# A recurrent, attention and feed-forward kernel: high and low state in one 128-column product, attention over a whole window, and feed-forward work on both sides of the candidate

## The chip, the cores and the metric

The kernel runs on one core of a Trainium2 chip. The metric is the time of one execution on the device in microseconds (us); lower is better. PE is the matmul engine, DVE the vector engine, ACT the scalar engine, POOL the general engine, SP the queue that issues the transfers.

## What is computed

Four layers over x of 64 sequences, 128 time steps and 512 features (cut from the reference):

```python
def step(h, xs):                       # GRU, scanned over 128 time steps
    z = sigmoid(xzt + h @ U_z + vz)
    r = sigmoid(xrt + h @ U_r + vr)
    hh = tanh(xht + r * h @ U + vh)
    return (1 - z) * h + z * hh
x = x + cumsum_blocks_of_512(gru(cond, x) @ W.T + bias)            # "attn"
ys = cond / sqrt(512)
e = (x * ys) @ weight * rsqrt((ys*ys) @ (weight*weight) + eps)     # "cond"
prev = e one time step earlier, zeros first
r = sigmoid((mu_r*e + (1-mu_r)*prev) @ W_r)                        # "gate"
k = (mu_k*e + (1-mu_k)*prev) @ W_k                                 # "key"
out = x + r * (square(relu(k)) @ W_v)                              # "value"
```

xzt, xrt and xht are the input x times W_z, W_r and W; vz, vr and vh are the condition's products.

## The kernel before

The features lie on the partitions in four tiles of 128 (KT = 4, index m for the result's tile, k for the one summed over); the free axis is time and batch. The 128 time steps are cut into 16 windows of 8 steps; a window of one tile is 512 columns (8 steps x 64 sequences). While the recurrence walks through window g step by step, the rest of the layers is computed for window q = g - 1, and at the window's end the input projections of window g + 1.

Every product is taken in parts so that it is exact enough: each operand is a high part (a rounded copy) and a low part (what is left), and high x high, low x high and high x low are summed. The wide products (hproj, cond, key, gate, value, rproj, zproj) are float32 with 512 columns: per tile pair three matmuls (`passes`, lines 426 to 428), 12 per result tile, 48 per product. The recurrent products are float16 with 64 columns: `step_product` (line 433) issues 16 high x high and 16 low x high matmuls alternately as soon as the high state is there (semaphore h_hi or rh_hi), waits for the low state (h_ready or rh_ready), and issues 16 high x low. r, z and the candidate c have each such a product per step, and so has the attention weight (`attend`), applied to the state of the step before; that keeps the states in `now_parts`, of one step. Only window 0's states are kept whole (`first_states`), and window 1 does their attention product at once, with 512 columns (`first_attn`).

The order on each engine is written out by hand, and each engine works in order. A step on PE is `reset_update` (r and z), `attend`, `candidate`; between the steps stand two or three tiles of the feed-forward. The step's chain on the other engines:

- after r: DVE `reset_pre` (line 1219, ps_r plus projection), ACT sigmoid, DVE `reset_state` (three operations: high part of r*h, r*h, low part)
- after z: DVE `update` (line 1219), ACT sigmoid, POOL `keep` (two operations, h - z*h)
- after c: DVE `candidate_pre` (line 1219), ACT tanh, DVE `blend` (lines 1247, 1250, 1251 and 1263: z*hh, high state, state, low state)

Between these DVE has the feed-forward's work: `take_...` moves a product out of PSUM, `mix_key` and `mix_gate` mix with the step before (each behind an ACT operation, `prev_key` or `prev_gate`), `lo_xs`, `lo_xk`, `lo_xr` and `lo_x` make low parts (each behind an ACT copy, `hi_...` or `split_x`). POOL has `square` (relu's square), `lo_kact` (its low part) and `residual`. ACT also has `relu` and `take_gate`.

Of the kernel before, what the change touches and what calls it, by code (L numbers as in the profile page):

```python
# [9 lines left out]
F16 = mybir.dt.float16  # L10
U32 = mybir.dt.uint32
ALU = mybir.AluOpType
# [34 lines left out]
def gru_ffn_kernel(nc, x, weights, small, bias_row, out):  # L47
    ctx = ExitStack()
    with ctx:
# [20 lines left out]
        now_parts = sb("now_parts", [P, 2, KT, B], F16)  # L70
        att = sb("att", [P, KT, N])
        first_states = att.rearrange("p k n -> p (k n)").bitcast(F16).rearrange("p (c k n) -> p c k n", c=2, k=KT)
# [10 lines left out]
        cond_sq = stages[0]  # L83

# [24 lines left out]
        ps_r, ps_z, ps_c = (psum("ps_" + n, [P, 2, KT, B])[:, 0] for n in "rzc")  # L109
# [24 lines left out]

        r_pre, z_pre, c_pre = sem("r_pre"), sem("z_pre"), sem("c_pre")
# [42 lines left out]

        def attended(g, s):

            return STEPS * (g - 1) + s + 1
# [85 lines left out]
        def _(sp):  # L267
# [3 lines left out]
            def load_res(g, m):  # L271
                sp.dma_start(x2[:, m], x[g][:, m]).then_inc(res_in[m], 16)

            def load_att(g, m):
                if isinstance(g, int) and g == 1:
                    sp.wait_ge(acc["attn"], KT)
                else:
                    sp.wait_ge(xs_done, tiles(g - 1, m))
                    sp.wait_ge(x2_done, tiles(g - 1, m))
                sp.dma_start(att[:, m], x[g][:, m]).then_inc(att_in[m], 16)  # L280

            def store_out(q, m):
                sp.wait_ge(out_ready, tiles(q, m))
                sp.dma_start(out[q][:, m], x2[:, m]).then_inc(out_stored[m], 16)
# [37 lines left out]

            def window(g, first=False):
                q = g - 1
                for m in range(KT):
                    load_att(g, m)
                if first:
                    load_weight("value")
                    store_split("gate")
                else:  # L330
                    for j in range(KT):
                        sp.wait_ge(acc["cond"], tiles(q, j))
                        load_split("gate", HOME["gate"], j)
                    for j in range(KT - 1):
                        sp.wait_ge(key_used, (KT - 1) * q + j + 1)
                        load_split("value", HOME["value"], j)
                    sp.wait_ge(acc["key"], tiles(q, KT - 1))
                    load_split("value", HOME["value"], KT - 1)

                def next_r(j):  # L340
                    sp.wait_ge(acc["gate"], tiles(q, j))
                    load_split("w_r", HOME["w_r"], j)

                def next_x(j):
                    sp.wait_ge(kact_ready, tiles(q, j))
                    load_raw(g + 1, j)

                def next_z(j):
# [3 lines left out]
                if first:  # L352
                    sp.wait_ge(split_stored["gate"], 16)
                next_r(0)
                next_r(1)
                next_x(0)
                next_x(1)
                next_r(2)
                next_x(2)
                next_x(3)  # L360
                if first:
                    store_split("value")
                next_r(3)
                if first:
                    sp.wait_ge(split_stored["value"], 16)
                next_z(0)
                next_z(1)
                next_z(2)
                store_out(q, 0)
                store_out(q, 1)  # L370
                next_z(3)
                store_out(q, 2)
                store_out(q, 3)
# [1403 lines left out]
```

## Time and profile before

| | us |
|---|---|
| median of 3 runs | 2020.42 (2018.18 to 2024.34) |
| the profiled execution | 2020.19 |
| its span, first to last instruction | 2018.2 |
| PE busy | 1986.7 (98%) |
| DVE busy | 1278.5 (63%) |
| ACT busy | 567.9 (28%) |
| POOL busy | 476.6 (24%) |

Busy time of PE counts overlapping matmuls once, and the end of a matmul is modelled, so how fast PE goes is read from the starts of its instructions. PE's granted clock is 0.998 of the full one over the span.

### The profile page before, as it was taken

The page shows a single profiled execution, that of the slowest core. Times are in us where ns is not written, and L with a number is a line of the kernel's source. Part 1 is how long each engine was busy: PE and PEld are TensorE (multiplying, and loading weights), DVE is VectorE, ACT ScalarE, POOL GpSimd, SP SyncE. Part 2 cuts the span into 40 slices and gives each one's busy share as a digit, 9 for nine tenths or more (in the row PEclk, how much of TensorE's full clock was granted, in tenths as well). Part 3 has the DMA queues.
Part 4 walks back from the last instruction along what each step waited for, and adds up shares of the span by engine and source line. Part 5 has one row for each costly group of instructions (what it writes and reads, how often), then busy time and mean ns, then how long its engine had stood idle before and what let it go on. Part 6 is the DMA issues. An engine that isn't in the chain of part 4 may idle for free.

```text
span 2018.2 us, 67589 instructions
## 1 busy us (share of the span) xinstructions
PE 1986.7 (98%) x29952; PEld 1748.7 (87%) x29952; DVE 1278.5 (63%) x2285; ACT 567.9 (28%) x1120; POOL 476.6 (24%) x454
## 2 busy tenths in 40 slices
PE   8999999999999999999999999999999999999999
PEld 8878888888888888888888888888888888888888
DVE  5777666565665757656666566656656566575765
ACT  3234133131321313223132231313313132131324
POOL 0112313122140321403214032231312214032142
PEclk9999999999999999999999999999999999999999
DMA  7222634435344352443434444253443534435332
GB/s 295 106 106 75 227 110 127 147 108 164 99 137 137 111 163 93 141 135 126 139 106 140 132 128 140 94 165 109 127 147 100 167 110 136 140 107 166 129 108 83
DMA packets 82763, 266.30 MB, mean 132 GB/s; under 512 B 9297, under 2 KB 10449, under 8 KB 80082
## 3 DMA queue, kind: packets, MB, share of 16 engines
q1 hardware_dynamic: 82514, 262.32, 40.3%
q8 instruction: 236, 3.87, 0.8%
q14 instruction: 13, 0.11, 0.0%
HBM read 232.93 MB, written 29.36 MB: 130 GB/s over the span
## 4 chain that ended last, share of the span: by engine, by line
PE 89%; DVE 7%; issue 2%; ACT 1%; DMA 0%; DVEq 0%; SPq 0%; ACTq 0%
PE ps L426 20%; PE ps L428 19%; PE ps L427 19%; PE ps_c L433 8%; PE ps_r L433 8%; PE ps_z L433 7%; PE ps_last L433 7%; DVE x_parts L1307 1%; DVE work L1219 1%; DVE yy L1357 0%; DVE rh_parts L1228 0%; DVE work L1247 0%; ACT work L812 0%; PE ps_z L717 0%; ACT work L822 0%
## 5 line engine op out<-in xcount | busy, mean ns | idle before, releaser
L426 PE MATMUL ps<-x_parts,home 128*128 128x512 f32 (+1 forms) x1088 | 418.8, 385 | 3.0 <-issue 2.9
L428 PE MATMUL ps<-x_parts,home 128*128 128x512 f32 (+1 forms) x1088 | 411.6, 378 | 0.0
L427 PE MATMUL ps<-x_parts,home 128*128 128x512 f32 (+1 forms) x1088 | 410.9, 378 | 0.0
L1161 POOL TENSOR_TENSOR work<-work 128x256 f32<-128x256 f32 x127 | 105.3, 829 | 1255.5 <-ACT work L812 1255.5
L812 ACT ACTIVATE work<-work 128x256 f32<-128x256 f32 x254 | 105.8, 417 | 867.8 <-DVE work L1219 867.8
L426 PEld LDWEIGHTS ps<-x_parts,home 128*128 128x128 f32 x1088 | 206.0, 189 | 38.9 <-issue 3.8
L428 PEld LDWEIGHTS ps<-x_parts,home 128*128 128x128 f32 x1088 | 205.7, 189 | 38.8
L427 PEld LDWEIGHTS ps<-x_parts,home 128*128 128x128 f32 x1088 | 206.2, 189 | 35.9
L433 PE MATMUL ps_c<-rh_parts,w_u_h 128*128 128x64 f16 x6096 | 202.5, 193 | 11.2 <-issue 10.1
L433 PEld LDWEIGHTS ps_c<-rh_parts,w_u_h 128*128 128x128 f16 x6096 | 187.7, 98 | 15.5 <-issue 12.1
L433 PEld LDWEIGHTS ps_r<-now_parts,w_u_r 128*128 128x128 f16 x5712 | 173.2, 98 | 31.1 <-issue 31.1
L426 PE MATMUL ps<-a_parts,home 128*128 128x512 f32 (+1 forms) x512 | 199.4, 389 | 0.4 <-DVE yy L1555 0.3
L428 PE MATMUL ps<-a_parts,home 128*128 128x512 f32 (+1 forms) x512 | 196.2, 383 | 0.0
L427 PE MATMUL ps<-a_parts,home 128*128 128x512 f32 (+1 forms) x512 | 195.8, 382 | 0.0
L1219 DVE SCALAR_TENSOR_TENSOR work<-ps_r,unscale,rproj 128x256 f32<-128x256 f32 x127 | 61.1, 481 | 199.8 <-PE ps_r L433 199.8
L433 PE MATMUL ps_last<-now_parts,w_attn 128*128 128x64 f16 x5760 | 187.7, 193 | 0.0
L433 PE MATMUL ps_r<-now_parts,w_u_r 128*128 128x64 f16 x5712 | 187.3, 193 | 0.0
L433 PE MATMUL ps_z<-now_parts,w_u_z 128*128 128x64 f16 x5712 | 186.1, 193 | 0.0
L433 PEld LDWEIGHTS ps_last<-now_parts,w_attn 128*128 128x128 f16 x5760 | 176.3, 98 | 0.0
L433 PEld LDWEIGHTS ps_z<-now_parts,w_u_z 128*128 128x128 f16 x5712 | 174.8, 98 | 0.0
L1247 DVE TENSOR_TENSOR work<-work 128x256 f32<-128x256 f32 x127 | 75.2, 592 | 83.2 <-ACT work L822 83.2
L1307 DVE TENSOR_TENSOR x_parts<-raw,x_parts 128x512 fp32r<-128x512 f32 x124 | 118.7, 978 | 4.5 <-ACT x_parts L881 4.5
(150 smaller groups left out, 2903.0 us busy)
## 6 DMA issues: line engine op xcount, KB each, us to landing
home<-kept_cond SPq DMA_DIRECT2D x60, 512.0 KB, 4.7
home<-kept_key SPq DMA_DIRECT2D x60, 512.0 KB, 4.7
home<-kept_gate SPq DMA_DIRECT2D x60, 512.0 KB, 3.9
home<-kept_value SPq DMA_DIRECT2D x60, 512.0 KB, 3.8
home<-kept_w_r SPq DMA_DIRECT2D x56, 512.0 KB, 4.3
home<-kept_w_z SPq DMA_DIRECT2D x56, 512.0 KB, 4.7
raw<-x SPq DMA_DIRECT2D x64, 256.0 KB, 4.0
att<-x SPq DMA_DIRECT2D x60, 256.0 KB, 3.4
```

Of the source, the lines that this page charges most:

```text
L426: pe.matmul(ps_tile, w(0, k, m), data[:, 0, k], start=first, stop=False, **group)
L427: pe.matmul(ps_tile, w(0, k, m), data[:, 1, k], start=False, stop=False, **group)
L428: return pe.matmul(ps_tile, w(1, k, m), data[:, 0, k], start=False, stop=last, **group)
L433: return pe.matmul(ps_step[:, m], wt[w][:, wp, k, m * P:(m + 1) * P], data[:, dp, k], start=first, stop=last, skip_group_check=True)
L812: act.activation(buf, buf, ACT.Sigmoid).then_inc(done, 1)
L1161: pool.tensor_tensor(kept, zg, state, ALU.mult).then_inc(zh_done, 1)
L1219: dve.scalar_tensor_tensor(dst, ps_step, unscale[:, i:i + 1], at_step(proj, s), ALU.mult, ALU.add)\
L1247: dve.tensor_tensor(hc, hc, zg, ALU.mult).then_inc(zc_done, 1)
L1307: dve.tensor_tensor(dst[:, 1, m], src[:, m], dst[:, 0, m].bitcast(F32), ALU.subtract).then_inc(done, 1)
```

## The change

Three things, in all windows but the last (whose eight steps keep the old order, and the attention step by step):

1. The recurrent products (r, z and c, in all steps of all windows) use `paired_product`: 16 matmuls of low weight x high state with 64 columns, then, once the low state is there, 16 matmuls of high weight x (high and low state side by side) with 128 columns, into a pair of PSUM halves. DVE adds the two halves in two dependent operations in place of one (`add_projection`).
2. The states of a window are kept in `hist` (high and low, 512 columns), and the attention product of window q is done at once in step 0 of window g, 48 matmuls of 512 columns. ACT takes the result (`take_attn`), DVE adds x to it and scales it (`style`, two operations in place of one). `take_attended` goes; x comes in through `load_res`, in place of `load_att`.
3. The float32 work is put on both sides of the candidate: between z and c, and between c and the next r. The orders on ACT, DVE and POOL are written anew to go with it.

```diff
+            def paired_product(ps_pair, w, data, lo_ready, n, done):
+                for m in range(KT):
+                    for k in range(KT):
+                        pe.matmul(ps_pair[:, 0, m], weight(1, k, m), data[:, 0, k], start=m == 0 and k == 0, stop=False,
+                                  skip_group_check=True)
+                pe.wait_ge(lo_ready, n)
+                for m in range(KT):
+                    for k in range(KT):
+                        mm = pe.matmul(ps_pair[:, :, m], weight(0, k, m), data[:, :, k], start=False, stop=k == KT - 1,
+                                       skip_group_check=True)
+                mm.then_inc(done, 1)
...
-                step_products(g, 0)
+                reset_update(g, 0)
+                attn(q)
+                candidate(g, 0)
                 hidden_proj(g)
-                cond(q, 0, every, first)
-                cond(q, 1, every, first)
-                step_products(g, 1)
-                cond(q, 2, every, first)
-                cond(q, 3, every, first)
-                step_products(g, 2)
-                key(q, 0, first)
-                key(q, 1, first)
-                step_products(g, 3)
-                key(q, 2, first)
-                key(q, 3, first)
-                step_products(g, 4)
-                gate(q, 0, first)
-                gate(q, 1, first)
-                gate(q, 2, first)
-                step_products(g, 5)
-                gate(q, 3, first)
-                value(q, 0, first)
-                value(q, 1, first)
-                step_products(g, 6)
-                value(q, 2, first)
-                value(q, 3, first)
-                step_products(g, 7)
-                reset_proj(g + 1, every)
-                update_proj(g + 1, every)
+                cond(q, 0, every, first=first)
+                cond(q, 1, front, first=first)
+                reset_update(g, 1)
+                cond(q, 1, back, first=first)
+                cond(q, 2, front, first=first)
+                candidate(g, 1)
+                cond(q, 2, back, first=first)
+                cond(q, 3, every, first=first)
+                reset_update(g, 2)
+                key(q, 0, every, first)
+                candidate(g, 2)
+                key(q, 1, every, first)
+                key(q, 2, front, first)
+                reset_update(g, 3)
+                key(q, 2, back, first)
+                key(q, 3, front, first)
+                candidate(g, 3)
+                key(q, 3, back, first)
+                gate(q, 0, every, first=first)
+                reset_update(g, 4)
+                gate(q, 1, every, first=first)
+                candidate(g, 4)
+                gate(q, 2, every, first=first)
+                gate(q, 3, front, first=first)
+                reset_update(g, 5)
+                gate(q, 3, back, first=first)
+                value(q, 0, front, first)
+                candidate(g, 5)
+                value(q, 0, back, first)
+                value(q, 1, every, first)
+                reset_update(g, 6)
+                value(q, 2, every, first)
+                candidate(g, 6)
+                value(q, 3, every, first)
+                reset_update(g, 7)
+                reset_proj(g + 1, every)
+                candidate(g, 7)
+                update_proj(g + 1, every)
...
-                dve.scalar_tensor_tensor(dst, ps_step, unscale[:, i:i + 1], at_step(proj, s), ALU.mult, ALU.add)\
+                dve.scalar_tensor_tensor(dst, ps_pair[:, 0], unscale[:, i:i + 1], at_step(proj, s), ALU.mult, ALU.add)\
+                    .then_inc(first_done, 1)
+                dve.wait_ge(first_done, n)
+                dve.scalar_tensor_tensor(dst, ps_pair[:, 1], unscale[:, i:i + 1], dst, ALU.mult, ALU.add)\
                     .then_inc(done, 1)
```

Here `front` is the first half of a tile's 12 matmuls (or of a key row's four tiles) and `back` the second. On DVE the order of steps 2 and 3 reads now: reset_pre 2, take_cond 3, reset_state 2, update 2, mix_key 3, lo_xk 2, mix_gate 0, lo_xk 3, candidate_pre 2, mix_gate 1, blend 2, lo_xr 0, mix_gate 2, lo_xr 1, reset_pre 3, mix_gate 3, reset_state 3, update 3, lo_xr 2, lo_xr 3, candidate_pre 3, blend 3. On ACT, relu of tiles 0 and 1 stands ahead of tanh 3 and relu of 2 and 3 behind it; hi_kact 2 and 3 stand behind tanh 4.

PE in step 6 of window 2, before: r, z, attention (into ps_last) and candidate in a row (48 matmuls each), then 24 of the value product.

```order
L433 MATMUL ps_r<-now_parts,w_u_r 128x64 x48
L433 MATMUL ps_z<-now_parts,w_u_z 128x64 x48
L433 MATMUL ps_last<-now_parts,w_attn 128x64 x48
L433 MATMUL ps_c<-rh_parts,w_u_h 128x64 x48
L426 MATMUL ps2<-a_parts,home1 128x512
...
L426 MATMUL ps3<-a_parts,home1 128x512
```

PE at the same place now:

```order
L422 MATMUL ps_r<-hist,w_u_r 128x64 x16
L427 MATMUL ps_r<-hist,w_u_r 128x2x64 x16
L422 MATMUL ps_z<-hist,w_u_z 128x64 x16
L427 MATMUL ps_z<-hist,w_u_z 128x2x64 x16
L395 MATMUL ps2<-a_parts,home1 128x512
...
L422 MATMUL ps_c<-rh_parts,w_u_h 128x64 x16
L427 MATMUL ps_c<-rh_parts,w_u_h 128x2x64 x16
L395 MATMUL ps3<-a_parts,home1 128x512
```

The value product's tile ps2 (12 matmuls) has moved ahead of the candidate; only tile ps3 (12) stands between the candidate and the next step's r.

DVE from z of step 6 on, before (x_parts is lo_x, yy<-yy,ps is take_value, ps_last is the attention's result; the four lines from work<-work on are blend):

```order
L1219 SCALAR_TENSOR_TENSOR work<-ps_z,unscale,zproj 128x256
L1357 TENSOR_TENSOR yy<-yy,ps 128x512 x2
L1273 SCALAR_TENSOR_TENSOR att<-ps_last,unscale,att 128x4x64
L1307 TENSOR_TENSOR x_parts<-raw,x_parts 128x512 x2
L1219 SCALAR_TENSOR_TENSOR work<-ps_c,unscale,hproj 128x256
L1247 TENSOR_TENSOR work<-work 128x256
L1250 SCALAR_TENSOR_TENSOR now_parts<-work 128x256
L1251 SCALAR_TENSOR_TENSOR work<-work 128x256
L1263 TENSOR_TENSOR now_parts<-work,now_parts 128x256
L1357 TENSOR_TENSOR yy<-yy,ps 128x512
```

and now:

```order
L1316 SCALAR_TENSOR_TENSOR work<-ps_z,unscale,zproj 128x256
L1319 SCALAR_TENSOR_TENSOR work<-ps_z,unscale,work 128x256
L1390 TENSOR_TENSOR x_parts<-raw,x_parts 128x512 x2
L1316 SCALAR_TENSOR_TENSOR work<-ps_c,unscale,hproj 128x256
L1319 SCALAR_TENSOR_TENSOR work<-ps_c,unscale,work 128x256
L1434 TENSOR_TENSOR yy<-yy,ps 128x512
L1347 TENSOR_TENSOR work<-work 128x256
L1350 SCALAR_TENSOR_TENSOR hist<-work 128x4x64
L1351 SCALAR_TENSOR_TENSOR work<-work 128x256
L1357 TENSOR_TENSOR hist<-work,hist 128x4x64
```

A take_value stands now between the candidate's second read and blend; its end lets POOL's residual of that tile start.

POOL from step 3's keep (work) on, before: one square (raw), step 4's keep, then the other squares and all four lo_kact (a_parts).

```order
L1161 TENSOR_TENSOR work<-work 128x256
L1163 TENSOR_TENSOR work<-work 128x256
L1143 ISA
L1144 TENSOR_TENSOR raw<-raw 128x512
L1159 REGISTER_ALU
L1161 TENSOR_TENSOR work<-work 128x256
L1163 TENSOR_TENSOR work<-work 128x256
...
L1153 TENSOR_TENSOR a_parts<-raw,a_parts 128x512 x4
```

and now:

```order
L1235 TENSOR_TENSOR work<-work 128x256
L1237 TENSOR_TENSOR work<-work 128x256
L1218 ISA
L1219 TENSOR_TENSOR raw<-raw 128x512
...
L1227 TENSOR_TENSOR a_parts<-raw,a_parts 128x512 x2
L1233 REGISTER_ALU
L1235 TENSOR_TENSOR work<-work 128x256
L1237 TENSOR_TENSOR work<-work 128x256
L1227 TENSOR_TENSOR a_parts<-raw,a_parts 128x512 x2
```

All four squares stand now between the keeps of steps 3 and 4, with two lo_kact, and the other two behind step 4's keep.

## Rows read from the trace of the kernel before

**Rows 1.** The page: span, busy time, and the chain that ended last.

```profile
span 2018.2 us, 67589 instructions
...
PE 1986.7 (98%) x29952; PEld 1748.7 (87%) x29952; DVE 1278.5 (63%) x2285; ACT 567.9 (28%) x1120; POOL 476.6 (24%) x454
...
PE 89%; DVE 7%; issue 2%; ACT 1%; DMA 0%; DVEq 0%; SPq 0%; ACTq 0%
```

**Rows 2.** Timeline of PE, step 1: start us, us, instruction, idle before.

```profile
1021.24 1.57 PE L433 MATMUL ps_r<-now_parts,w_u_r 128*128 128x64 f16 x48
1022.65 1.56 PE L433 MATMUL ps_z<-now_parts,w_u_z 128*128 128x64 f16 x48
...
1027.45 0.47 PE L426 MATMUL ps<-a_parts,home 128*128 128x512 f32 x1
1027.77 0.39 PE L427 MATMUL ps<-a_parts,home 128*128 128x512 f32 x1
...
1032.79 0.39 PE L428 MATMUL ps<-a_parts,home 128*128 128x512 f32 x1
1033.02 1.57 PE L433 MATMUL ps_r<-now_parts,w_u_r 128*128 128x64 f16 x48
```

**Rows 3.** Timeline of PE, window 1: the 48 matmuls of first_attn.

```profile
128.55 0.38 PE L426 MATMUL ps<-att,w_attn 128*128 128x512 f16 x1
...
138.69 0.38 PE L428 MATMUL ps<-att,w_attn 128*128 128x512 f16 x1
138.91 1.56 PE L433 MATMUL ps_c<-rh_parts,w_u_h 128*128 128x64 f16 x48
```

**Rows 4.** Waits of PE over the span: total us, times, longest.

```profile
PE ps_c L433 <- issue: 10.1, 17, 1.3
...
PE ps L426 <- issue: 2.9, 6, 0.7
```

**Rows 5.** Timeline of DVE, steps 0 to 2.

```profile
1016.73 0.48 DVE L1219 SCALAR_TENSOR_TENSOR work<-ps_c,unscale,hproj 128x256 f32<-128x256 f32 x1
...
1018.15 0.43 DVE L1250 SCALAR_TENSOR_TENSOR now_parts<-work 128x256 f16<-128x256 f32 x1
1018.50 0.42 DVE L1251 SCALAR_TENSOR_TENSOR work<-work 128x256 f32<-128x256 f32 x1
1019.02 0.42 DVE L1263 TENSOR_TENSOR now_parts<-work,now_parts 128x256 f16<-128x256 f32 x1
...
1022.86 0.48 DVE L1219 SCALAR_TENSOR_TENSOR work<-ps_r,unscale,rproj 128x256 f32<-128x256 f32 x1 [1.13 <-PE ps_r L433]
...
1024.69 0.42 DVE L1232 TENSOR_TENSOR rh_parts<-work,rh_parts 128x256 f16<-128x256 f32 x1
...
1033.95 0.75 DVE L1345 SCALAR_TENSOR_TENSOR raw<-yy,vec,raw 128x512 f32<-128x512 f32 x1 [0.93 <-ACT raw L846]
```

**Rows 6.** Busy us by engine in step 2 (x instructions).

```profile
1033.02:1044.20 11.18, 11.18 (x217) 10.02 (x217) 8.81 (x19) 5.37 (x10) 2.34 (x2) 1.00 0.31 95
```

The columns are the stretch, its length, then busy time of PE, PEld (weight loads), DVE, ACT and POOL, PE's clock, and the DMA's share and GB/s.

**Rows 7.** Timeline of POOL and DVE in step 4.

```profile
1062.32 3.23 POOL L1144 TENSOR_TENSOR raw<-raw 128x512 f32<-128x512 f32 x3
...
1063.59 1.05 DVE L1247 TENSOR_TENSOR work<-work 128x256 f32<-128x256 f32 x1 [0.48 <-ACT work L822]
...
1065.50 2.90 POOL L1153 TENSOR_TENSOR a_parts<-raw,a_parts 128x512 fp32r<-128x512 f32 x2
...
1065.74 1.52 DVE L1251 SCALAR_TENSOR_TENSOR work<-work 128x256 f32<-128x256 f32 x1
...
1067.37 1.33 DVE L1263 TENSOR_TENSOR now_parts<-work,now_parts 128x256 f16<-128x256 f32 x1
```

**Rows 8.** Timeline of DVE and POOL in step 6.

```profile
1091.19 2.82 DVE L1307 TENSOR_TENSOR x_parts<-raw,x_parts 128x512 fp32r<-128x512 f32 x2
...
1091.72 3.44 POOL L1149 TENSOR_TENSOR x<-x,yy 128x512 f32<-128x512 f32 x2
```

**Rows 9.** The page: a group of float16 weight loads: busy us, mean ns.

```profile
L433 PEld LDWEIGHTS ps_z<-now_parts,w_u_z 128*128 128x128 f16 x5712 | 174.8, 98 | 0.0
```

More of the change, by code:

```diff
@@ new lines, in window @@
+                tanh(g, 2)
+                prev_gate(q, 2)
+                hi_xr(q, 1)
+                prev_gate(q, 3)
+                if first:
+                    hi_weight("gate", range(2, KT))
+                reset_gate(g, 3)
+                hi_xr(q, 2)
+                update_gate(g, 3)
+                hi_xr(q, 3)
+                relu(q, 0)
+                relu(q, 1)
+                tanh(g, 3)
+                keep_last(q)
+                relu(q, 2)
+                relu(q, 3)
@@ L1165, in window, with last_window @@
             def window(g):
+                q = g - 1
+                keep(g, 0)
+                keep(g, 1)
+                keep(g, 2)
+                keep(g, 3)
+                for m in range(KT):
+                    square(q, m)
+                lo_kact(q, 0)
+                lo_kact(q, 1)
+                keep(g, 4)
+                lo_kact(q, 2)
+                lo_kact(q, 3)
+                keep(g, 5)
+                residual(q, 0)
+                residual(q, 1)
+                keep(g, 6)
+                residual(q, 2)
+                residual(q, 3)
+                keep(g, 7)
+            def last_window(g):
                 q = g - 1
@@ new lines, in window @@
+                lo_xk(q, 3)
+                candidate_pre(g, 2)
+                mix_gate(q, 1)
+                blend(g, 2)
+                lo_xr(q, 0)
+                mix_gate(q, 2)
+                lo_xr(q, 1)
+                if first:
+                    lo_weight("gate", range(0, 2))
+                reset_pre(g, 3)
+                mix_gate(q, 3)
+                reset_state(g, 3)
+                update(g, 3)
+                lo_xr(q, 2)
+                lo_xr(q, 3)
+                if first:
+                    lo_weight("gate", range(2, KT))
@@ new lines, in window @@
+                new_state(g, 3)
+                reset(g, 4)
+                update(g, 4)
+                new_state(g, 4)
+                if first:
+                    lo_weight("value")
+                reset(g, 5)
+                update(g, 5)
+                new_state(g, 5)
+                take_value(q, 0)
+                reset_pre(g, 6)
+                take_value(q, 1)
+                reset_state(g, 6)
+                update(g, 6)
+                lo_x(g + 1, 0)
+                lo_x(g + 1, 1)
```

518 lines of the change are left out of this document (282 added, 236 removed).

## The prediction

> **What bounds the kernel now.** The page first: the matmul queue is busy for 98% of the span and the chain that ended last is 89% PE [rows 1]. One look at the order of PE's work says what it is busy with: in each window of eight time steps, eight runs of small float16 products stand between 512-column float32 products, and the next piece starts as the last one ends. So the time is the sum of PE's start intervals, plus what it waits. Three intervals, read from starts and not from durations (which overlap): a 64-column float16 product every 1.41 us / 48 = 29.2 ns; a 512-column float32 product every 5.02 us / 22 = 0.228 us, but 0.32 us after the first one that follows a float16 run, so each return to float32 costs 0.09 us more [rows 2]; a 512-column float16 product every 10.14 us / 47 = 0.2157 us [rows 3]. The waits view charges PE with hardly a wait for another engine inside the windows, and with 13.0 us of "issue" in 23 pieces [rows 4]: those lie in or right behind the long float16 runs (192 products of 29 ns in a row).
>
> **PE's own sum.** (1) Each of the 127 x 3 recurrent products was 48 products of 64 columns, 1.402 us. Now 16 have 64 columns and 16 have 128. No row shows a 128-column one; between 29.2 ns (64 columns) and 215.7 ns (512) a straight line gives 55.8 ns, and it can hardly lie far from it. So 16 x 29.2 + 16 x 55.8 = 1.360 us, 0.042 less: the columns that stream are 3072 in both, only the cost of a start goes. 381 x 0.042 = **-15.9 us**. (2) The attention product of one window was 8 x 1.402 = 11.21 us, now 48 x 0.2157 = 10.35; window 1 had it already, and the last window keeps the old form, so 14 x 0.86 = **-12.0 us**. (3) The runs are cut: before, r, z, attention and candidate stood in one run per step; now the float32 work stands between z and the candidate too, except in step 0. That is 7 more returns to float32 in each of 14 windows, 98 x 0.09 = **+8.8 us** (bounds 0 and 0.11 each). (4) The longest run of 29 ns products falls from 192 to 64 with wider ones among them. I take all of the 13.0 us of "issue" as gone, and since a stretch without work begins on the page only when the last product's modelled end (193 ns, against 29 ns to the next start) has passed, 23 x 0.16 = 3.8 us more: **-16.8 us** (bounds 0 and -20). Together -35.9 us. By this alone the kernel would be at 1984.
>
> **What the cuts do to the cover.** PE runs in order, and the chain of a step runs on DVE and ACT beside what PE has queued in between. Two covers change. Between z and candidate PE had the attention product (1.40 us), now 12 float32 products (2.8): more. Between candidate and the next step's r it had 24 float32 products (5.6 us) or 36, now 18 (4.2 us) in steps 1 to 5 and 12 (2.8 us) in step 6. And the chain grows: every pre-activation is two dependent DVE operations now. A dependent one starts 0.5 us after its predecessor, so +0.53 us on the candidate's chain. Before, from the first read of ps_c to the end of the low state it takes 1019.02 + 0.42 - 1016.73 = 2.7 us [rows 5]; now 3.2, plus 0.2 from PE. PE needs the high state at the cover's end and the low state 16 products (0.47 us) later, at 4.65 us (3.3 in step 6). With an idle DVE that leaves 1.2 us in steps 1 to 5, and -0.1 in step 6. DVE is not idle there. Three places:
>
> (5) Steps 1 to 3, where DVE also does the mixing of the feed-forward. In step 2 of the window shown DVE is busy 8.81 of 11.18 us with 19 operations [rows 6]. Counting the new order from one low state to the next gives 22 operations, at 8.81/19 each 10.2 us; what it cannot fill is the wait for ACT ahead of a mix_key (0.93 us [rows 5]), six dependent starts of 0.1 and about 0.5 us beside POOL's keep: 12.2 us or somewhat more against PE's 11.1. The candidate's first read stands behind mix_key, two lo_xk and mix_gate. With the 0.6 us that step 1 lacks already for the same reason: 2.0 us per window (bounds 0 and 3.5).
>
> (6) Steps 3 and 4, POOL. Where POOL works on SBUF at the same time, DVE's operations on SBUF take turns with it: blend's third and fourth, 0.42 us each alone, take 1.52 and 1.33 beside POOL's squares and subtractions, each ending just behind a POOL operation; the four from 1063.59 to 1068.70 take 5.1 us in place of 1.7 [rows 5, 7]. Before, that is step 4, whose cover is 36 products (8.3 us): nothing shows on PE. Now all four squares stand right behind keep of step 3, relu of the first two tiles ahead of tanh on ACT, and the cover is 4.2 us. The first square can't start before keep has ended, so blend meets about three squares of 1.1 us: 6 us from ps_c to the low state, with the 0.2 and a late start of 0.8 behind lo_xr about 6.5 against 4.65, 1.9 us per window (bounds 0 and 3). In step 4 the last two subtractions of lo_kact (1.45 us each) start just as tanh ends; they meet the last two operations of blend: 0.7 us (bounds 0 and 2).
>
> (7) Step 6. DVE has two lo_x ahead of the candidate's first read (together 2.82 us where POOL works beside them [rows 8]), take_value inside the chain, and that very operation releases a residual of 1.7 us on POOL beside blend's first two. With a late start of about 0.8 us and 1.3 us behind the residual: 2.2 us per window (bounds 0.1 and 4).
>
> Steps 0, 5 and 7 have covers of 4.2 to 11 us and little on POOL: nothing. The attention's results now go through one ACT and two DVE operations per tile while PE does 12 us of candidate and hidden projection; that hides them, as in window 1. The residual's load replaces att's, and has the whole of update_proj to land in. Sum of (5) to (7): 6.8 us per window, in 14 windows **+95 us**. The first and last windows' longer chains: **+2 us**.
>
> **The sum.** The profiled execution took 2020.19 us, 2.0 above its span and within 0.3 of the median. 2020.2 - 35.9 + 95 + 2 = **2081 us**, 3% slower. The change turns at 2.4 us of waiting per window (2020.2 = 1986 + 14 x 2.4).
>
> **A rule against a row.** The product of 128 columns is taken at 55.8 ns. The Trainium skill, TensorE: Matmul & The Clock Gate, Back-to-back issue gap, puts a sustained stream of weight load and 128-column product at about 81 ns each, and the isolated one at N/2.4 + 2.5 ns; the trace agrees with the second (29.2 and 215.7 ns, each with its own weight load). By the first, term (1) would be an estimated +137 us.
>
> **Rivals.** A: the covers hold. The extra DVE work fits its idle time, the squares fall into another gap, and at most 1 us per window stays: 1986 to 2000 us, say **1990**, faster. For it: all of steps 1 to 4 hangs on margins of 1 to 2 us, and a PE that waits once gives DVE the time back. Against: the turn-taking is in the rows, and step 6 lacks margin even without POOL. B: POOL and DVE take full turns, all four of blend's operations in steps 3, 4 and 6 behind POOL operations: bounds of (5) to (7) added, less what one wait gives the next, 10 us per window: **2126**. C: weights bound the wide product. If a 128-column product could start only when its own weight load of 98 ns [rows 9] is through, (1) turns to 381 x (16 x 29.2 + 16 x 98 - 1402) = +241 us, and with (5) to (7) the kernel is at **2338**. Against it: 64-column products start every 29 ns with a load each. D: it does what it says only in part: the switches of (3) cost nothing and the "issue" time stays (it belongs to the code, not to the runs): +8 us on the forecast, inside its range.
>
> **Chances.** Forecast (2040 to 2115) 0.61; A 0.22; in between, 1.9 to 2.9 us per window, 0.07; B 0.07; C 0.03. The range 1988 to 2125 takes in the forecast with its bounds, most of A and the middle. Within 0.3% (6 us, about what a measurement of this kernel can tell) is the middle: 0.07; faster 0.22; slower 0.71. Predicted: 2081 us.
>
> **What would show it.** In the after profile's PE rows: 16 products of 64 and 16 of 128 columns in 1.36 us; 48 wide ones of attention in 10.4 us; 15 first float32 products with 0.32 us per window; "issue" near 0. Waits of PE's ps_r on DVE's state, about 2 us in steps 3, 4 (the r product behind steps 2 and 3) and 7, and in the DVE rows blend beside squares at 1 us or more each. If PE's ps_r shows no such waits, A is right and (5) to (7) are wrong; if they stand but are behind ps_c, the reset chain was the tight one, which I take as covered (2.8 us from r's first read to its last, under 4.2).

## The result: 3.5% slower where 3% was forecast, with the waits spread otherwise

| | before | after |
|---|---|---|
| median | 2020.22 (4 runs) | 2090.36 (4 runs, 2090.01 to 2090.54) |
| ratio | | 1.0345 [1.0328, 1.0361] |
| the profiled execution, its span | 2020.19, 2018.2 | 2090.18, 2088.3 |
| start of window 1; windows 1 to 14; the last one (us) | 125.7; 1737.8; 154.7 | 133.2; 1789.2; 165.9 |
| one window, mean of 2 to 14 (first r product to first r product) | 123.52 | 127.58 |

The forecast was 2081 (1988 to 2125). The time lies in the likeliest case's own range. The page of the kernel after, beside [rows 1]:

```profile
span 2088.3 us, 45927 instructions
...
PE 1992.4 (95%) x19152; PEld 1639.8 (79%) x19152; DVE 1433.0 (69%) x2610; ACT 566.2 (27%) x1120; POOL 460.4 (22%) x454
...
PE 59%; DVE 33%; ACT 5%; issue 3%; DVEq 0%; DMA 0%; SPq 0%; ACTq 0%
```

There are 10,800 fewer matmuls, yet the chain that ended last is now DVE for a third, where DVE had 7%: PE waits for the state's chain. The waits of PE over the span (beside [rows 4]: total us, times, longest):

```profile
PE ps_r L422 <- DVE hist L1350: 39.6, 31, 2.5
PE ps_r L427 <- DVE hist L1357: 33.0, 69, 1.6
...
PE ps L395 <- DVE home L1496: 2.8, 1, 2.8
...
PE ps_c L427 <- DVE rh_parts L1332: 1.3, 4, 0.5
PE ps_c L422 <- DVE rh_parts L1328: 0.9, 1, 0.9
PE ps_r L422 <- issue: 0.8, 1, 0.8
```

L1350 writes the high state, L1357 the low one. They hold r up, the candidate hardly waits (1.3 and 0.9 us, 2.0 of it in the last window, which keeps the old order), and "issue" has fallen from over 13 us to 0.8. Where in the window r waits is in the starts of PE's float16 products, steps 1 to 7 of the window of [rows 2] (start us, us, instruction, idle before):

```profile
1058.71 0.64 PE L422 MATMUL ps_r<-hist,w_u_r 128*128 128x64 f16 x16
...
1060.08 0.63 PE L422 MATMUL ps_z<-hist,w_u_z 128*128 128x64 f16 x16
1060.55 1.06 PE L427 MATMUL ps_z<-hist,w_u_z 128*128 128x128 f16 x16
1061.41 0.47 PE L395 MATMUL ps<-a_parts,home 128*128 128x512 f32 x1
1061.72 0.39 PE L396 MATMUL ps<-a_parts,home 128*128 128x512 f32 x1
...
1069.89 0.64 PE L422 MATMUL ps_r<-hist,w_u_r 128*128 128x64 f16 x16
1070.75 1.07 PE L427 MATMUL ps_r<-hist,w_u_r 128*128 128x128 f16 x16 [0.22 <-DVE hist L1357]
...
1076.42 1.06 PE L427 MATMUL ps_c<-rh_parts,w_u_h 128*128 128x128 f16 x16
...
1083.19 0.64 PE L422 MATMUL ps_r<-hist,w_u_r 128*128 128x64 f16 x16 [1.55 <-DVE hist L1350]
1084.06 1.07 PE L427 MATMUL ps_r<-hist,w_u_r 128*128 128x128 f16 x16 [0.23 <-DVE hist L1357]
...
1094.69 0.64 PE L422 MATMUL ps_r<-hist,w_u_r 128*128 128x64 f16 x16
...
1096.84 1.07 PE L427 MATMUL ps_r<-hist,w_u_r 128*128 128x128 f16 x16 [1.51 <-DVE hist L1357]
...
1108.78 1.07 PE L427 MATMUL ps_r<-hist,w_u_r 128*128 128x128 f16 x16 [0.66 <-DVE hist L1357]
...
1130.30 0.64 PE L422 MATMUL ps_r<-hist,w_u_r 128*128 128x64 f16 x16 [0.99 <-DVE hist L1350]
```

The z product takes 1.33 us from its first start to the first float32 one (0.47 for 16 of 64 columns, 0.86 for 16 of 128), so a 128-column matmul starts every 54 to 56 ns. The float32 product that follows starts 0.31 us after the first, as in [rows 2]. Idle time in a timeline begins with a modelled end; counted from the starts, less the normal interval, PE waits in this window 0.07 + 0.39 us for the high and the low state at step 2's r, 1.71 + 0.39 at step 3's, 1.68 and 0.82 for the low state at steps 4 and 5, and 1.15 + 0.39 at step 7's: **6.6 us**. In the mean of windows 2 to 14 it is 5.99, as step 4's r waits 1.07 in the mean: in five of these windows PE's granted clock falls to half in step 3, PE loses 1.6 us there to slow products, and step 4's r then waits 0 to 0.5 us (last section). The mean hides that time and the window does not: it takes 127.6 us either way (128.0 in one of the five). An undisturbed window below is one without such a fall. Once r has waited for the high state, 0.39 us more for the low one come with it, since DVE needs two more operations for that and 16 narrow matmuls cover only 0.47 us.

What r waits for are three different things. DVE and POOL of the kernel after, in steps 2 and 3 (steps as PE runs them):

```profile
1072.82 0.75 DVE L1422 SCALAR_TENSOR_TENSOR raw<-yy,vec,raw 128x512 f32<-128x512 f32 x1 [0.93 <-ACT raw L865]
...
1077.77 1.25 DVE L1390 TENSOR_TENSOR b_parts<-raw,b_parts 128x512 fp32r<-128x512 f32 x1
1078.94 1.22 DVE L1422 SCALAR_TENSOR_TENSOR raw<-yy,vec,raw 128x512 f32<-128x512 f32 x1
1080.09 0.68 DVE L1390 TENSOR_TENSOR b_parts<-raw,b_parts 128x512 fp32r<-128x512 f32 x1
1080.69 0.47 DVE L1316 SCALAR_TENSOR_TENSOR work<-ps_c,unscale,hproj 128x256 f32<-128x256 f32 x1
...
1091.29 0.47 DVE L1316 SCALAR_TENSOR_TENSOR work<-ps_c,unscale,hproj 128x256 f32<-128x256 f32 x1
...
1092.76 0.49 DVE L1347 TENSOR_TENSOR work<-work 128x256 f32<-128x256 f32 x1 [0.48 <-ACT work L842]
1093.28 1.15 DVE L1350 SCALAR_TENSOR_TENSOR hist<-work 128x256 f16<-128x256 f32 x1
1094.35 1.26 DVE L1351 SCALAR_TENSOR_TENSOR work<-work 128x256 f32<-128x256 f32 x1
1095.71 1.07 DVE L1357 TENSOR_TENSOR hist<-work,hist 128x256 f16<-128x256 f32 x1
```

```profile
1077.73 0.74 POOL L1235 TENSOR_TENSOR work<-work 128x256 f32<-128x256 f32 x1 [10.98 <-ACT work L832]
1078.55 1.06 POOL L1237 TENSOR_TENSOR work<-work 128x256 f32<-128x256 f32 x1
...
1091.92 4.58 POOL L1219 TENSOR_TENSOR raw<-raw 128x512 f32<-128x512 f32 x4
```

In step 2 the candidate's product has run through by 1077.3 (1076.42 + 16 x 0.056), and DVE reads it at 1080.69, behind two mixes and two lo_xk. In step 3 the read is still some 0.6 us late (1091.29, behind a lo_xr; in step 4 the read comes 1.09 us after the start of the candidate's 128-column products, which would be 1090.70 here), and then three of blend's operations run at 1.07 to 1.26 us in place of 0.42, beside POOL's four squares. In step 6 it is the residual: the high state's operation takes 1.38 us and ends 0.3 us behind POOL's, which began at 1128.57.

```profile
1128.86 1.38 DVE L1350 SCALAR_TENSOR_TENSOR hist<-work 128x256 f16<-128x256 f32 x1
...
1128.57 1.38 POOL L1223 TENSOR_TENSOR x<-x,yy 128x512 f32<-128x512 f32 x1 [0.18 <-DVE yy L1434]
```

### The profile page after: what moved, and what is told of

It is laid out like the page before. It is cut to its first block, busy times and chain, and to the rows that moved or that the text cites. A ratio compares the mean times of both kernels' runs of the same rounds, so it can differ in the third digit from the quotient of the medians.

```text
span 2088.3 us, 45927 instructions
## 1 busy us (share of the span) xinstructions
PE 1992.4 (95%) x19152; PEld 1639.8 (79%) x19152; DVE 1433.0 (69%) x2610; ACT 566.2 (27%) x1120; POOL 460.4 (22%) x454
## 4 chain that ended last, share of the span: by engine, by line
PE 59%; DVE 33%; ACT 5%; issue 3%; DVEq 0%; DMA 0%; SPq 0%; ACTq 0%
PE ps L395 15%; PE ps L397 14%; PE ps L396 14%; DVE work L1316 4%; PE ps_r L427 4%; DVE raw L1422 4%; DVE work L1319 3%; PE ps_z L427 3%; PE ps_c L427 3%; DVE hist L1350 2%; DVE hist L1357 2%; DVE work L1351 2%; DVE b_parts L1390 2%; DVE x_parts L1390 2%; DVE work L1329 2%
## 5 line engine op out<-in xcount | busy, mean ns | idle before, releaser
L832 ACT ACTIVATE work<-work 128x256 f32<-128x256 f32 x254 | 106.0, 417 | 832.1 <-DVE work L1319 832.1
L427 PE MATMUL ps_r<-hist,w_u_r 128*128 128x128 f16 x2032 | 137.6, 222 | 33.0 <-DVE hist L1357 33.0
L842 ACT ACTIVATE work<-work 128x256 f32<-128x256 f32 x127 | 53.0, 417 | 427.7 <-DVE work L1319 427.7
L427 PEld LDWEIGHTS ps_r<-hist,w_u_r 128*128 128x128 f16 x2032 | 116.6, 99 | 41.4 <-DVE hist L1357 41.1
L427 PE MATMUL ps_z<-hist,w_u_z 128*128 128x128 f16 x2032 | 139.6, 224 | 0.0
L427 PE MATMUL ps_c<-rh_parts,w_u_h 128*128 128x128 f16 x2032 | 135.2, 220 | 1.4 <-DVE rh_parts L1332 1.3
L422 PEld LDWEIGHTS ps_r<-hist,w_u_r 128*128 128x128 f16 x2032 | 66.4, 98 | 78.8 <-DVE hist L1350 59.5
L1422 DVE SCALAR_TENSOR_TENSOR raw<-yy,vec,raw 128x512 f32<-128x512 f32 x120 | 97.0, 809 | 40.8 <-ACT raw L865 40.8
L427 PEld LDWEIGHTS ps_z<-hist,w_u_z 128*128 128x128 f16 x2032 | 120.5, 100 | 0.0
L422 PE MATMUL ps_r<-hist,w_u_r 128*128 128x64 f16 x2032 | 81.3, 194 | 40.4 <-DVE hist L1350 39.6
L395 PE MATMUL ps<-b_parts,home 128*128 128x512 f32 (+1 forms) x304 | 119.1, 392 | 0.6 <-ACT zproj L1096 0.6
L427 PEld LDWEIGHTS ps_c<-rh_parts,w_u_h 128*128 128x128 f16 x2032 | 116.2, 98 | 2.1 <-DVE rh_parts L1332 2.1
```

What stands on the lines that cost most here:

```text
L395: pe.matmul(ps_tile, w(0, k, m), data[:, 0, k], start=first, stop=False, **group)
L422: pe.matmul(ps_pair[:, 0, m], weight(1, k, m), data[:, 0, k], start=m == 0 and k == 0, stop=False, skip_group_check=True)
L427: mm = pe.matmul(ps_pair[:, :, m], weight(0, k, m), data[:, :, k], start=False, stop=k == KT - 1, skip_group_check=True)
L832: act.activation(buf, buf, ACT.Sigmoid).then_inc(done, 1)
L842: act.activation(hc, hc, ACT.Tanh).then_inc(c_tanh, 1)
L1422: dve.scalar_tensor_tensor(raw[:, m], y_now[:, m], vec[:, mu, m:m + 1], raw[:, m], ALU.mult, ALU.add)\
```

## The experiments

All ratios are against the kernel before, run on the same chip (each of the three groups of runs had a chip of its own; the medians of the kernel before were 2022.47, 2023.13 and 2024.12). Waits of "step 4" are those of step 4's r product, and so on. "Period" is the mean window, read as in the table above.

### Is it the pairs? Three ways to take them away

**Everything but the pairs** (`e3_no_pairs`):

```diff
-                paired_product(pair_r, "u_r", last_state(s), h_ready, products(g, s), r_acc)
+                step_product(ps_r, "u_r", last_state(s), h_ready, products(g, s), r_acc)
...
-                    .then_inc(first_done, 1)
-                dve.wait_ge(first_done, n)
-                dve.scalar_tensor_tensor(dst, ps_pair[:, 1], unscale[:, i:i + 1], dst, ALU.mult, ALU.add)\
                     .then_inc(done, 1)
```

(z and the candidate likewise.)

> The changed kernel with the products of before (48 of 64 columns, high and low summed in one PSUM half) and one DVE operation per pre-activation: the wide attention product and the work on both sides of the candidate stay. Theory (the second additions on DVE are what costs): as in the run with one addition (2003), plus 16 us for the narrow products, less the 1.1 us per window that r waited there for the low state, which is asked for 0.93 us after the high one now and not 0.47: 2003 + 16 - 14 = 2005, up to 2012 if issue time comes back; faster than before by 0.4 to 0.9%. Rival (cutting the runs, with its returns to the wide products, costs what the attention product saves): 2015 to 2025, no gain over before.

Measured: 2008.56 us (6 runs), 0.9934 [0.9919, 0.9949], period 122.45, with one wait left, 0.26 us at step 7's r. The wide attention and the new order are worth 12 to 15 us, and the covers of 18 and 12 float32 products hold with one addition. The 82 us between this run and the kernel after hang on the pairs.

**The pairs alone, in the kernel before** (`e4_pairs_only`): its `step_product` and `add_projection` replaced by `paired_product` and the two additions, nothing else.

> The kernel before with the paired product and its two additions alone (attention step by step, feed-forward between the steps only, all orders as before). Theory: PE's stream is 16 us shorter, part of the 17 us of issue time goes (the runs of 29 ns products are shorter), and the covers of 24 and 36 wide products hold for the longer chain: 1995 to 2006, waits of r for the state under 0.5 us per window. Cover of the reset chain is z and attention, 2.8 us, just what it needs: a wait of 0 to 0.3 us per step at the candidate is possible, up to 2020. Rival 2 (the pairs themselves cost, by their adds or their 128-column products): 2040 or more.

Measured: 2083.03 us (4 runs), 1.0305 [1.0288, 1.0322]. A miss by 77 us; the time is that of rival 2 (2040 or more). The waits of PE:

```profile
PE ps_c L455 <- DVE rh_parts L1250: 27.9, 31, 1.3
PE ps_c L460 <- DVE rh_parts L1254: 20.0, 61, 0.9
PE ps_r L455 <- DVE now_parts L1272: 10.4, 14, 0.7
PE ps L428 <- DVE x_parts L1329: 6.2, 14, 0.4
```

Here it is the candidate that waits. Step 2 on DVE and PE shows how:

```profile
1071.24 0.75 DVE L1367 SCALAR_TENSOR_TENSOR raw<-yy,vec,raw 128x512 f32<-128x512 f32 x1 [0.93 <-ACT raw L864]
1071.91 0.48 DVE L1238 SCALAR_TENSOR_TENSOR work<-ps_r,unscale,rproj 128x256 f32<-128x256 f32 x1
...
1073.39 0.43 DVE L1250 TENSOR_TENSOR rh_parts<-work 128x256 f16<-128x256 f32 x1 [0.48 <-ACT work L830]
```

```profile
1073.88 0.64 PE L455 MATMUL ps_c<-rh_parts,w_u_h 128*128 128x64 f16 x16 [0.88 <-DVE rh_parts L1250]
1074.74 1.07 PE L460 MATMUL ps_c<-rh_parts,w_u_h 128*128 128x128 f16 x16 [0.22 <-DVE rh_parts L1254]
```

The old order has z and one attention product, 2.8 us, between r and the candidate. The mix ahead of r's first read, and the half microsecond of a second addition behind it, are more than that. So the new order was not what cost the time: the pairs cost 61 us in the old order too, at other places.

**The second addition left out of the kernel after** (`e2_one_add`; the high weight x low state half goes unread, PE does all its matmuls):

```diff
-                    .then_inc(first_done, 1)
-                dve.wait_ge(first_done, n)
-                dve.scalar_tensor_tensor(dst, ps_pair[:, 1], unscale[:, i:i + 1], dst, ALU.mult, ALU.add)\
                     .then_inc(done, 1)
```

> The changed kernel with the second of the two DVE operations of every pre-activation left out (the product of high weight and low state is computed but not added). Theory (the longer DVE chain against shorter covers): each step's DVE queue is 1.5 us shorter and the candidate's chain 0.5: step 3's wait (2.10) falls to some 0.4, step 2's (0.46) to 0, step 7's (1.54) to 1.0, steps 4 and 5 by 0.3 each; 3.4 us x 14 and 4 us in window 0: 2090 to about 2038. Rival 1 (POOL alone): only what is beside POOL moves, at most 1 us per window, 2076 to 2090. Rival 2 (PE's own stream): 2090.

Measured: 2003.36 us (2 runs), 0.9912 [0.9891, 0.9933], period 122.30 with 1.4 us of waits in it. Better than expected: leaving out one DVE operation per product takes 87 us away. With the additions gone, even blend beside the squares nearly fits: 0.43 and 0.31 us are left at steps 4 and 5, where 1.68 and 0.82 stood. It also prices the pairs on PE. Steps 1 to 3 are free of waits in this run and in the one without pairs: 11.11 us against 11.28, so a pair saves 0.057 us.

### Which of the named places cost how much

**POOL's large operations cut to 8 of 512 columns** (`e1_pool_short`: squares, kact's subtraction and the residual, whose results are so left out but for 8 columns):

```diff
-                pool.tensor_tensor(raw[:, m], raw[:, m], raw[:, m], ALU.mult).then_inc(relu_sq, 1)
+                pool.tensor_tensor(raw[:, m, 0:8], raw[:, m, 0:8], raw[:, m, 0:8], ALU.mult).then_inc(relu_sq, 1)
```

> The changed kernel with POOL's squares, lo_kact and residual cut to 8 of 512 columns (their results are left out but for those columns); keep stays whole, all waits stay. Theory (POOL and DVE take turns on SBUF): the waits of PE's r product for the low state in steps 4 and 5 (1.07 and 0.82 us per window in the changed kernel) vanish and that in step 7 (1.54) falls by 0.9: 2.8 us x 14 windows, from 2090 to 2051. Rival 1 (DVE is late by the number of its own operations alone): no change, 2088 to 2092, the waits as they are. Rival 2 (the cost lies in PE's own stream): no change either.

Measured: 2042.07 us (2 runs), 1.0103 [1.0082, 1.0125], period 124.47. The waits at steps 4 and 5 are gone, step 7's falls from 1.54 to 0.22, those at steps 2 and 3 stay (0.46, 2.10). Timeline of PE from 1035 to 1150 us, the r products of steps 2 and 3 with their waits (step 7's 0.22 is read from the starts):

```profile
1046.35 1.07 PE L427 MATMUL ps_r<-hist,w_u_r 128*128 128x128 f16 x16 [0.23 <-DVE hist L1357]
...
1058.78 0.64 PE L422 MATMUL ps_r<-hist,w_u_r 128*128 128x64 f16 x16 [1.54 <-DVE hist L1350]
1059.65 1.42 PE L427 MATMUL ps_r<-hist,w_u_r 128*128 128x128 f16 x16 [0.23 <-DVE hist L1357]
```

The last row takes 1.42 us in place of 1.07 because PE's granted clock is 0.50 from 1060.2 to 1063.6 us. Six of the windows 1 to 14 have such a fall, and here it does cost: these windows take 125.3 us, the others from window 2 on 123.7. In an undisturbed window the short operations are therefore worth 127.57 - 123.74 = 3.83 us, not the 3.11 of the means, and that is what the waits say: 1.68 + 0.82 + 1.32.

**The mixing cut to 8 columns** (`e10_short_mixing`: mix_key, mix_gate and lo_xr on DVE; their results are left out but for 8 columns):

```diff
-                dve.scalar_tensor_tensor(raw[:, m], y_now[:, m], vec[:, mu, m:m + 1], raw[:, m], ALU.mult, ALU.add)\
+                dve.scalar_tensor_tensor(raw[:, m, 0:8], y_now[:, m, 0:8], vec[:, mu, m:m + 1], raw[:, m, 0:8], ALU.mult, ALU.add)\
```

> The changed kernel with DVE's mix_key, mix_gate and lo_xr cut to 8 of 512 columns (the rest of their results is left out), all chains and waits as they are. Theory (in steps 1 to 3 DVE's queue is longer than PE's step): the waits ahead of r in steps 2 and 3 (0.46 and 2.10 us) vanish, the one in step 4 (1.07, beside POOL) stays within 0.5: 2.6 us x 14, 2090 to 2054. Rival (the chain from ps_c to the state is too long in itself, whatever else DVE has to do): 2080 to 2090.

Measured: 2042.19 us (2 runs), 1.0097 [1.0072, 1.0121], period 124.34. The waits at steps 2 and 3 go (0 and 0.13), those at steps 5 and 7 stay (0.82, 1.54). Step 4's is 1.00 us in every window, where it was 1.68 in an undisturbed one: the late read of the candidate in step 3 fed it with 0.7 us. No clock falls inside the windows 1 to 14 of this run. The two cuts take 3.83 and 3.24 us from an undisturbed window, together 7.1 where the waits are 6.6: the 0.7 us of step 4's wait goes with either cut. So there are two causes of about the same size. They sit in different steps but for step 4, where a full DVE queue starts the chain late and POOL's squares stretch it.

### Would another order save the pairs?

**Cover moved behind the candidate** (`e7_cover_step6`): half of the float32 products that stand between z and c go behind c, tanh of step 3 goes ahead of relu, and in step 6 DVE does the new state first.

```diff
                 reset_update(g, 2)
-                key(q, 0, every, first)
+                key(q, 0, front, first)
                 candidate(g, 2)
+                key(q, 0, back, first)
                 key(q, 1, every, first)
...
                 update(g, 6)
+                new_state(g, 6)
+                take_value(q, 2)
                 lo_x(g + 1, 0)
                 lo_x(g + 1, 1)
-                candidate_pre(g, 6)
-                take_value(q, 2)
-                blend(g, 6)
```

> The changed kernel with half of the wide products that stand between z and the candidate moved behind the candidate in steps 1 to 6 (6 ahead, 24 behind; in step 6 6 and 18), with tanh of step 3 ahead of relu on ACT, and in step 6 blend ahead of take_value and lo_x on DVE. Theory: the cover of the state grows by 1.36 us, so steps 2, 4, 5 and 7 wait no more and step 3 some 0.7: waits 6.0 to 0.8 us per window, 2090 to about 2018. The reset chain has 2.8 us of cover, which is just enough. Rival 1 (DVE has too much to do in any order): step 2 and 3 wait as before, 2060 or more. Rival 2: the waits move to the candidate, behind the reset chain: 2050 to 2080, with ps_c waiting on rh_parts.

Measured: 2090.13 us (4 runs), 1.034 [1.0323, 1.0358], period 127.38: a miss by 72 us, and the time of the kernel after. Rival 2 is what happened, above its price. Most of the waits have moved:

```profile
PE ps_c L427 <- DVE rh_parts L1332: 27.5, 75, 0.7
PE ps_c L422 <- DVE rh_parts L1328: 14.4, 17, 1.1
PE ps L395 <- DVE x_parts L1390: 10.5, 15, 0.7
PE ps L395 <- issue: 9.8, 13, 0.8
```

From the starts of one window, r waits 0.8 us in place of 6.6, and the candidate 3.8 in place of 0; 0.9 us stand ahead of reset_proj, and 0.9 ahead of a gate product with no releaser in the trace (the last row), whose cause stays open. A step has two chains, r to candidate and candidate to r, and one amount of float32 work to cover both. In this move, what was given to one was taken from the other.

**Step 6 alone** (`e6_step6_free`): the kernel after with only the DVE order of step 6 from above.

> The changed kernel with DVE's order of step 6 alone changed: candidate_pre and blend first, then take_value of tile 2 and the two lo_x. Theory: the wait of the r product in step 7 (1.54 us) falls to the chain's bare lack of 0.2; some of it comes back as reset_proj waiting for x_parts, since four lo_x now lie between blend and it (0 to 0.9): 0.4 to 1.3 us x 14, 2072 to 2085. Rival (the chain is too long in itself, the placement does not matter): 2088 to 2092.

Measured: 2097.65 us (2 runs), 1.0371 [1.0346, 1.0396]. A miss, outside both ranges. Its window is 0.5 us longer than that of the kernel after (128.09). Step 7's wait falls from 1.54 to 0.20 us as expected, but the operations of lo_x are later by more than their cover, and reset_proj waits for them in every window, where up to 0.9 us was expected:

```profile
PE ps L395 <- DVE x_parts L1390: 23.6, 15, 1.7
```

Two orders were tried. That no order saves the pairs is not shown.

### Versions that are faster than both, by about 1%

The gains over the kernel before are small, but each interval below stays under 1 by 0.6% or more.

**No pairs, and in step 6 the new state (`new_state` is candidate_pre and blend) ahead of take_value and the last lo_x** (`e8_no_pairs_step6`, on top of `e3_no_pairs`):

```diff
                 lo_x(g + 1, 1)
-                candidate_pre(g, 6)
-                take_value(q, 2)
-                blend(g, 6)
+                new_state(g, 6)
                 lo_x(g + 1, 2)
                 lo_x(g + 1, 3)
+                take_value(q, 2)
```

> The kernel without pairs, and in step 6 take_value of tile 2 moved on DVE behind blend and two lo_x, so that POOL's residual does not run beside blend. Theory: what is left of the wait in step 7 goes (0.3 to 0.7 us in 14 windows), 4 to 9 us below the kernel without pairs. Rival: that wait is gone already by the shorter chain: the same within 2 us.

Measured: 2005.69 us (6 runs), 0.992 [0.9904, 0.9936], period 122.22. The last wait of 0.26 us is gone. The median is 3 us lower than without the move, less than expected, and the intervals overlap: only the window, 0.23 us shorter, speaks for it.

**A pair for z alone, in every step** (`e12_z_pair`), for z is not on either chain:

```diff
-                step_product(ps_z, "u_z", last_state(s), h_ready, products(g, s), z_acc)
+                paired_product(pair_z, "u_z", last_state(s), h_ready, products(g, s), z_acc)
```

> The kernel of e8 (no pairs, step 6 in the new order) with the paired product and its two additions for z alone, in all steps. Theory: z's second addition is in DVE's queue (0.5 us per step) but not on the chain from r to the candidate's high state or from the candidate to the state, so it costs only where DVE's queue is full, in steps 2 and 3: PE's stream is 5 us shorter and waits come back by 0 to 1 us per window there: 2005.7 - 5.3 + 0 to 14 = 2001 to 2014. Rival (any second addition costs its 0.5 us wherever it stands): 8 x 0.5 x 14, some 2050.

Measured: 2007.64 us (5 runs), 0.9924 [0.9911, 0.9938], period 122.14. PE saves 0.5 us per window and 0.43 of it goes into a new wait at step 4's r; window 0 takes 0.9 us more than in `e8_no_pairs_step6`. Window 1 takes 3.1 us more: its wait for a weight buffer (`home`, a buffer that holds one product's weights) is 2.8 us in place of 1.2, and the clock falls once behind it. The rival's 2050 is out.

**z pairs in steps 0 and 4 to 7 only** (`e13_z_pair_late`), where DVE has room: `if s in (0, 4, 5, 6, 7)` around it.

> As e12_z_pair, with pairs for z only in steps 0 and 4 to 7, where DVE has hardly any feed-forward work between the products. Theory: nothing comes back: 79 products x 0.042 = 3.3 us less than the kernel of e8, 2002. Rival (keep on POOL starts 0.5 us later and meets the candidate's chain in steps 4 and 6): up to 0.5 us per window more, 2003 to 2010.

Measured: 2003.30 us (4 runs, 2003.02 to 2003.38), **0.990 [0.9885, 0.9915]**, period 121.91. It is the lowest median, and 4 us below `e12_z_pair` on the same chip, 3 of them in window 1. Against the kernel of `e8_no_pairs_step6` the intervals overlap; the window is 0.31 us shorter, window 0 is 1.3 us longer.

```profile
PE 93%; DVE 5%; ACT 1%; issue 1%; DMA 0%; SPq 0%; DVEq 0%; ACTq 0%
```

PE is again 93% of the chain that ended last, with DVE at 5%.

## Why the prediction came out, term by term

The forecast of 2081 was 9 us low. Its direction and its cause hold: PE's stream got shorter, and r's waits for the state, behind the longer chain, took more than that back. The sizes of (1) and of (5) to (7) one by one were off, and the term for the first and last windows was much too small.

- **(1) Pairs on PE, -15.9.** Measured 0.057 us each where 0.042 stood: 381 x 0.057 = -21.7. The width was right (54 to 56 ns against 55.8).
- **(2) to (4), wide attention, returns, issue: -12.0 + 8.8 - 16.8 = -20.0.** The run without pairs has them alone, with the new order. Its window is 1.07 us shorter than before, 1.33 without its 0.26 of waiting; 13 such windows are -17.3, in place of the -18.6 that 13 of 14 shares would be. The single parts agree: the 48 wide matmuls stand as in [rows 3], a return costs 0.09 us and there are 15 in a window, and issue is 0.8 us over the span. Rival D (issue stays, switches are free) is out.
- **(5) Steps 1 to 3, 2.0 us per window.** Measured 2.56 at the r products of steps 2 and 3, and 3.24 by the run with short mixing, which takes 0.7 from step 4's wait too: inside the bounds of 0 to 3.5, undersized. DVE's row of step 2, as in [rows 6]:

```profile
1069.89:1083.19 13.30, 11.53 (x127) 9.46 (x127) 12.02 (x23) 6.07 (x13) 1.81 (x2) 1.00 0.38 124
```

  It takes in 23 operations and 12.0 us, 0.52 each; from one low state to the next there are the 22 that were counted, at 0.46. The rows above show the larger part of the difference: lo_xk and mix_gate at 1.25 and 1.22 us, 1.05 more than elsewhere, where POOL's keep runs (1077.73 to 1079.61). Turn-taking reaches into step 2 as well, and was costed there at 0.5 us in all. No run shortens keep, so that this is turn-taking is read from the rows alone.
- **(6) POOL in steps 3 and 4, 1.9 and 0.7.** Measured 1.68 and 0.82 in an undisturbed window. In step 3 the squares meet the last three of blend's operations and not the first: the first (1092.76, when tanh had ended) took 0.49. The high state was then still in time for step 4's r, and PE waited for the low one alone. The mechanism is the one named, the late start behind lo_xr included (0.8 was taken, some 0.6 is there): with short POOL operations both waits are 0, and with short mixing the first is 1.00.
- **(7) Step 6, 2.2.** Measured 1.54, inside 0.1 to 4. The residual on POOL meets one operation of blend, for 1.0 us, not two.
- **Sum of (5) to (7), 6.8 per window, +95 us.** Measured 6.6 in an undisturbed window. The window says the same for all: with one addition it is 122.30, of which 1.42 are waits, so 120.88 without any, and the kernel after takes 127.58, which is 6.7 more, 14 x 6.7 = 94. So near a total is partly luck: 0.56 too little in (5) stands against 0.2 and 0.7 too much in (6) and (7), and the clock's fall, which nothing in the prediction spoke of, only took the place of a wait.
- **First and last windows, +2.** This is the term that was missed: window 1 starts 7.5 us later, 4.6 of it in longer waits of r for the state in window 0, where the chain has the same two additions. With one addition it starts at 125.5, as before, so all 7.5 hang on the second one. The last window's waits grew by some 3.4 us from starts. Window 1 has a wait of its own for a weight buffer (`home`, 2.8 us, in the waits above) that nothing in the prediction spoke of. Roughly, -6 from (1), +2 from (2) to (4), -1 from (5) to (7), +10 from here and +3 from that wait make 8 of the 9 us.
- **Rivals.** A (1990, the covers hold) is out for the pairs, and is what happens without them. B (2126) is out: only parts of blend took turns. C (a wide product waits for its own load, 2338) is out by the starts at 54 to 56 ns. The Trainium skill, TensorE: Matmul & The Clock Gate, Back-to-back issue gap, gives about 81 ns for a sustained stream of this kind; the trace disagrees (54 to 56 ns), and agrees with the N/2.4 + 2.5 ns that the section gives for a single product.
- **What was taken without a run behind it:** that the reset chain is covered. In windows 1 to 14 of the kernel after it is, with 12 float32 products there. With half of them moved away the candidate waits 3.8 us per window, and in the old order, with z and one attention product as cover, 48 us over the span.

## What to carry to other kernels

A saving on the engine that sets the time is not free if it lengthens the chain which that engine waits for at every step: 0.057 us saved per product on PE stood against one more dependent DVE operation, and the two together lost 82 us. Before such a change, add up for each step both chains of the recurrence, with everything queued ahead of their first operation and every operation of another engine beside them, and hold the sum against the step; moving the cover from one chain to the other here mostly changed the name in the waits view. Where a product can be widened off the chain (here z, in the steps where DVE has room), a small part of the gain may be kept: 0.3 us per window here, and over the whole time not clear of the noise. And when a part is cut away to price it, compare windows, not only totals: a fall of the clock cost nothing in one kernel and 1.6 us each in the other.

## What the runs showed that was not expected

- PE's granted clock falls to its lower level, 1.2 GHz, for 3 to 4 us at a time, five times in windows 1 to 14, each in a step 3 right behind r's two waits (1.71 and 0.39 us); in the kernel before there is none in these windows (window 0 has some in both). The other nine windows have the same two waits and no fall. Three stretches of the kernel after, with the clock as the third figure from the end of a row (the rest as in [rows 6]):

```profile
444.00:447.00 3.00, 1.31 (x28) 1.20 (x29) 2.86 (x7) 2.15 (x4) 0.00 (x0) 1.00 0.46 149
447.00:450.00 3.00, 3.00 (x41) 3.00 (x38) 2.96 (x7) 0.92 (x2) 0.00 (x0) 0.53 0.03 5
...
1467.00:1471.00 4.00, 3.81 (x49) 3.82 (x49) 3.96 (x9) 0.93 (x3) 0.00 (x0) 0.59 0.00 0
```

  In the first, PE was busy for 1.31 of 3 us. It costs next to nothing here: step 3 takes 13.1 us in place of 11.5, step 4 takes 11.1 in place of 12.8, as r waits less there, and the window is as long as the others but for one (0.4 us). With short POOL operations there is no such wait behind it, and each fall costs 1.6 us (six of them, 10 us of that run's time). The kernels in which step 3's r waits little have no fall in windows 2 to 14: short mixing, one addition, no pairs.
- DVE takes turns with POOL not only in blend but in lo_xk and the mixes too, where they happen beside an operation of POOL's (0.68 and 0.75 us become 1.25 and 1.22). Its reads of the recurrent products in PSUM (256 columns) ran at 0.46 to 0.49 us in all 762 cases, beside POOL or not.
- Two causes in different steps of one loop added up nearly (3.83 + 3.24 us against 6.6 of waits), though steps 3 and 4 follow one another. They overlap in 0.7 us of step 4's wait, which has both causes: PE's wait in step 3 did not give DVE its time back.
